# First probability transposes of an attention and expert-MLP kernel, cut into 64-row tiles and placed behind the scores

**Profiler page.** One profiled execution on the slowest core, in us unless ns is written; L12 is line 12 of the kernel. 1 busy time (PEld: TensorE's weight loads), 2 busy tenths in 40 slices (PEclk: granted clock), 3 DMA queues, 4 the chain that ended last, 5 costly groups with the idle time before them and its releaser, 6 DMA issues.

```text
span 399.7 us, 12550 instructions
## 1 busy us (share of the span) xinstructions
PE 376.0 (94%) x3730; PEld 336.9 (84%) x3730; DVE 344.8 (86%) x1138; ACT 219.9 (55%) x658; POOL 227.4 (57%) x339
## 2 busy tenths in 40 slices
PE   1777989999999999999999999999999999999995
PEld 1555878889989988889989988889988999999984
DVE  2887899999999999999999999999999999896751
ACT  2554566555565666555556666555556566655430
POOL 2513266666555566666555566666555566555552
PEclk9997999999999999999999999999999999999998
DMA  7712101111111111111111111111111111001000
GB/s 182 172 41 41 24 10 35 33 36 36 36 20 23 36 36 33 33 36 36 36 23 27 29 36 34 34 34 36 36 32 24 23 21 22 19 18 21 14 13 29
DMA packets 54869, 14.59 MB, mean 37 GB/s; under 512 B 44962, under 2 KB 54850, under 8 KB 54850
## 3 DMA queue, kind: packets, MB, share of 16 engines
q1 hardware_dynamic: 52130, 13.65, 15.8%
q10 hardware_dynamic: 2720, 0.71, 0.8%
HBM read 10.14 MB, written 4.19 MB: 36 GB/s over the span
## 4 chain that ended last, share of the span: by engine, by line
PE 87%; DVE 5%; issue 2%; SPq 2%; POOL 1%; DMA 1%; ACT 1%; POOLq 0%; DVEq 0%
PE U L388 12%; PE U L390 11%; PE U L389 11%; PE B L504 7%; PE B L365 7%; PE A L406 6%; PE A L405 6%; PE A L404 6%; PE B L397 5%; PE A L353 5%; PE A L374 4%; PE A L336 2%; PE A L477 2%; PE U L494 2%; DMA GU_raw<-in_L_ffn_gate_up_proj 1%
## 5 line engine op out<-in xcount | busy, mean ns | idle before, releaser
L388 PE MATMUL U<-WU_hi,X_hi 128*128 128x384 f32 (+1 forms) x256 | 96.3, 376 | 1.1 <-DVE X_lo L771 0.9
L389 PE MATMUL U<-WU_lo,X_hi 128*128 128x384 f32 (+1 forms) x256 | 87.4, 342 | 0.0
L390 PE MATMUL U<-WU_hi,X_lo 128*128 128x384 f32 (+1 forms) x256 | 87.4, 341 | 0.0
L830 POOL TENSOR_TENSOR GW<-GT,WG 128x384 f32<-128x384 f32 x64 | 52.9, 827 | 52.6 <-DVE WG L763 52.6
L550 ACT ACTIVATE GT<-U 128x192 f32<-128x192 f32 x128 | 42.8, 335 | 65.1 <-PE U L390 63.7
L796 POOL TENSOR_TENSOR rs<-ag,half 128x1 f32<-128x1 f32 x64 | 35.1, 549 | 62.8 <-DVE ag L618 62.8
L834 POOL TENSOR_TENSOR AW<-AU,GW 128x384 f32<-128x384 f32 x64 | 64.3, 1004 | 6.2
L543 ACT ACTIVATE PT<-B 128x512 f32<-128x512 f32 x64 | 38.9, 608 | 31.6 <-PE B L365 31.6
L406 PE MATMUL A<-DN_hi,AT_lo 128*128 128x256 f32 x192 | 54.4, 283 | 0.0
L404 PE MATMUL A<-DN_hi,AT_hi 128*128 128x256 f32 x192 | 54.4, 283 | 0.0
L405 PE MATMUL A<-DN_lo,AT_hi 128*128 128x256 f32 x192 | 54.3, 283 | 0.0
(11 more groups left out here) (81 smaller groups left out, 850.4 us busy)
## 6 DMA issues: line engine op xcount, KB each, us to landing
out<-X SPq DMA_DIRECT2D x32, 128.0 KB, 1.7
X<-in_x SPq DMA_DIRECT2D x28, 128.0 KB, 2.1
VB<-in_ctx SPq DMA_DIRECT2D x128, 16.0 KB, 2.1
GU_raw<-in_L_ffn_gate_up_proj SPq DMA_DIRECT2D x8, 192.0 KB, 4.6
CTX<-in_ctx SPq DMA_DIRECT2D x28, 32.0 KB, 1.8
DN_raw<-in_L_ffn_down_proj SPq DMA_DIRECT2D x8, 96.0 KB, 2.9
X<-in_x ACTq DMA_DIRECT2D x1, 256.0 KB, 2.9
WC_raw<-in_L_xattn_Wc ACTq DMA_DIRECT2D x4, 64.0 KB, 4.4
```

What stands on the lines that cost most here:

```text
L388: pe.matmul(o, X2_hi[:, k, :], WU_hi[:, k, cols], start=(k == 0), stop=False)
L389: pe.matmul(o, X2_hi[:, k, :], WU_lo[:, k, cols], start=False, stop=False)
L390: m = pe.matmul(o, X2_lo[:, k, :], WU_hi[:, k, cols], start=False, stop=(k == KC - 1))
L830: pool.tensor_tensor(GW[:, cols].rearrange("p (g i) -> p g i", i=I), GT[:, cols].rearrange("p (g i) -> p g i", i=I), WG[:, n * h:(n + 1) * ...
```

**Old kernel.**

| what | value |
|---|---|
| median of 3 executions | 400.97 us |
| lowest and highest | 399.67 and 402.11 us |
| the profiled execution: its own time | 401.46 us |
| the profiled execution: span in the trace | 399.7 us |
| TensorE busy, share of the span | 376.0 us, 94% |
| VectorE busy | 344.8 us, 86% |
| ScalarE busy | 219.9 us, 55% |
| GpSimd busy | 227.4 us, 57% |
| TensorE's share of the chain that ended last | 87% |
| mean granted clock of TensorE, share of full speed | 0.987 |

**Task.**

```python
# attention: 16 heads of 16 features in 4 groups; keys = values = ctx
scores = jnp.einsum('bghsd,bgtd->bghst', qh, kh) * scale
probs = jax.nn.softmax(scores, axis=-1)
out = jnp.einsum('bghst,bgtd->bghsd', probs, vh)
x = x + out.reshape(b, s, D_MODEL) @ Wc.T + bc          # q is layernorm(x)
# MLP on layernorm(x): router, then eight experts weighted by group
h = jnp.einsum('th,goh->tgo', x, gu)
gate, up = jnp.split(h, 2, axis=-1)
act = jax.nn.silu(gate) * up
y = jnp.einsum('tgi,ghi->tgh', act, dn)
out = jnp.einsum('tg,tgh->th', w_tg, y)
```

**Change tried.** The banks B0 and U1 become the two halves of one tensor BU of two banks. The first half of the probabilities, 128 rows by 512 columns, was transposed by four transposes of 128 rows; it is now transposed by eight of 64 rows each, the upper rows into the bank of B0 and the lower rows into the bank of U1, the bank of the odd up pieces. They are issued behind the scores instead of ahead of them. Their waits stay ahead of the scores, with one more, for the gated result of the odd up piece that used the bank last. The copy by ScalarE reads 256 columns from either bank and writes PT with the same layout as before. Up piece 1 of a step also waits for that copy.

```diff
-        B = [bank("B0"), bank("B1")]
-        U = [bank("U0"), bank("U1")]
+
+        BU = stack.enter_context(nc.psum_tensor("BU", [P, 2, 512], F32))
+        B = [BU[:, 0, :], bank("B1")]
+        U = [bank("U0"), BU[:, 1, :]]
+        FB = {(i, g): BU[:, i, g * S:(g + 1) * S] for i in range(2) for g in range(NG)}
...
-            def probs_t(p, b):
-                pe.wait_ge(probs, 2 * p + b + 1)
-                if b == 1:
-                    pe.wait_ge(pt_ready, 2 * p + 1)
-                elif not isinstance(p, int) or p >= 4:
+            def wait_first_probs(p):
+                pe.wait_ge(probs, 2 * p + 1)
+                if not isinstance(p, int) or p >= 4:
                     pe.wait_ge(a_lo, 2 * p - 6)
                 elif p > 0:
                     pe.wait_ge(pt_ready, 2 * p)
+                if not isinstance(p, int) or p > 2:
+                    pe.wait_ge(au_ready, 4 * p - 8)
+                else:
+                    pe.wait_ge(prep_lo, NU if p else NGU)
+
+            def first_probs_t(p):
+
                 for g in range(NG):
-                    m = pe.transpose(B[0][:, g * P:(g + 1) * P], PR[:, b, g * P:(g + 1) * P], ident[:, :])
+                    for i in range(2):
+                        rows = slice(S * i, S * i + S)
+                        m = pe.transpose(FB[i, g], PR[rows, 0, g * P:(g + 1) * P], ident[rows, rows])
+                m.then_inc(p_t, 1)
+
+            def second_probs_t(p):
+                pe.wait_ge(probs, 2 * p + 2)
+                pe.wait_ge(pt_ready, 2 * p + 1)
+                for g in range(NG):
+                    m = pe.transpose(BU[:, 0, g * P:(g + 1) * P], PR[:, 1, g * P:(g + 1) * P], ident[:, :])
                 m.then_inc(p_t, 1)
...
+                if j == 1 and (not isinstance(q, int) or q < PAIRS - 2):
+                    pe.wait_ge(pt_ready, 2 * q + 5)
                 o = U[j % 2][:, 0:WID[j]]
...
+                        pe.wait_ge(pt_ready, 1)
...
                 if v is not None:
-                    probs_t(v, 0)
+                    wait_first_probs(v)
                 if s is not None:
...
                     score_tiles(s)
+                if v is not None:
+                    first_probs_t(v)
                 prepare(prep[0])
...
                 if v is not None:
-                    probs_t(v, 1)
+                    second_probs_t(v)
...
             def p_evac(p, b):
                 act.wait_ge(p_t, 2 * p + b + 1)
-                act.activation(PT[:, b, :, :, :, :].rearrange("p gg hp b t -> p (gg hp b t)"), B[0][:, :],
-                               ACT.Copy).then_inc(pt_ready, 1)
+                if b == 0:
+                    act.activation(PT[:, b, :, :, :, :].rearrange("p gg hp b t -> p b (gg hp) t"),
+                                   BU[:, :, 0:D].rearrange("p b (g t) -> p b g t", t=S), ACT.Copy).then_inc(pt_ready, 1)
+                else:
+                    act.activation(PT[:, b, :, :, :, :].rearrange("p gg hp b t -> p (gg hp b t)"), BU[:, 0, :],
+                                   ACT.Copy).then_inc(pt_ready, 1)
```

**After the run.** Slower: a run takes 0.94% more time than it did.

The changed kernel takes 405.06 us (404.75 to 406.69), the kernel before 401.37 us beside it: a ratio of 1.0094, 95% interval 1.0075 to 1.0113. It is slower, by about 3.7 us.

The account below looks back on a forecast made before the run. The prediction took TensorE to bound the kernel. Halved transposes (0.44 to 0.22 us) less one extra shape change (about 0.17) gave 0.05 us a step, 32 times 1.6 us less: 399.4 us, range 394.0 to 403.0.

Parts of the forecast that it names:

- a sum over 32 equal steps: Whole kernel: time is what TensorE executes, the step of about 11.2 us repeating for all 32 pairs; 1.6 us less.
- the new wait ahead of the scores should cost nothing: TensorE, ahead of the scores: the added wait for the gated piece was put at no cost.
- 0.22 us less for the halved transposes: First probability transposes: rows and streamed columns halve, two run side by side, so 0.44 becomes 0.22 us a step.
- 0.17 more for one further change of tile shape: Between 32-row scores and the full array: 64-row tiles add one shape change, about 0.17 us a step.
- 0.05 less a step: Steady step on TensorE: net of halved transposes and the extra shape change, 32 times, 1.6 us less.
- the extra change of shape might be free: Rival, at the 64-row tiles: the extra change costs nothing, gain 7 us, time 394; no chance of its own given.
- weight loads of 128 columns might keep the eight tiles at 0.44 us: Rival, at the transposes: weight loads set the 0.11 us pace, so 406.4 us; slower by over 0.5% given 0.19.
- VectorE can follow: VectorE, idle for 0.78 us a step, was said to be able to follow so small a gain.

**Why the prediction was wrong.**

**The main cause.** The change made the kernel slower, 405.06 us against 401.37 (ratio 1.0094, 1.0075 to 1.0113), because TensorE idles in the pipeline's fill ahead of the scores of the second and the third step, and then runs the fill for longer at half pace, at which a matmul takes about twice as long. It idles because the odd up bank, which the new transposes use, is also a bank in which weights are prepared, so that new waits, first for the prepared up weights and then for all prepared weights, stand ahead of the scores. That was shown from two sides. With these waits moved behind the scores, and nothing else changed, the kernel took 399.9 us (400.7 for the kernel before, beside it). With the waits left where they are and five needless transposes put in front of each, so that TensorE works instead of idling, it took 399.58 us (401.5 for the kernel before, beside it). The idle time itself is only 1.22 + 1.09 = 2.3 us of the 5 us that the fill lost. Half pace is what comes on top, though its share was not measured by itself: in the traced executions the values of the first pair took 1.08 us after idling and 0.65 with the needless transposes, although the scores before them started within 0.1 us of each other.

**The step that failed: a sum over 32 equal steps.** The prediction multiplied one steady step by 32 and left the fill out. It said that the new wait ahead of the scores should cost nothing. For the gated result, which is what the wait is for in steady steps, that is right: no idle time appears there. Only at its first use, in the fourth pair, TensorE stands still for 0.84 us ahead of the scores, and it does not add to the delay: the output projections on either side of it come 5.19 and 5.07 us later than in the kernel before, which idles for 0.94 us elsewhere in that step. In the first three pairs the same lines of the diff wait for the prepared weights instead, and the prediction put nothing down for them. In the traces the full steps then begin about 5.0 us late, and by the end the later steps, each 0.047 us shorter (11.160 instead of 11.207), have given back only 1.3 us: the spans are 403.4 and 399.7 us, 3.7 apart.

**The net of a steady step was right, but not where it comes from.** The prediction had 0.22 us less for the halved transposes, 0.17 more for one further change of tile shape, and so 0.05 less a step. The step did get 0.047 us shorter. But with four whole transposes put behind the scores and no 64-row tiles at all it got just as short (11.152 us), and that kernel took 397.4 us, against 400.7 for the kernel before beside it. There the transposes add 0.59 and the up matmul behind them 0.19; with the eight half tiles it is 0.39 and 0.39. So, in the same place, the halving saves 0.20 us, the change of shape in front of the up matmul costs 0.20, and the tiles bring nothing. The 0.05 is the place: leaving the shape of the scores costs 0.20 us in front of the up matmul (0.39 against 0.19), but 0.15 in front of a transpose (0.59 against 0.44). The Trainium skill, "TensorEngine Tiling (Array Packing)", Key Properties, says that a change of tiling mode drains TensorE; the 0.15 to 0.20 us at each change here agree.

**The rivals that the prediction named.** That the extra change of shape might be free was wrong, as the 0.20 us show. That weight loads of 128 columns might keep the eight tiles at 0.44 us was wrong too: with the change of shape in front of them they take 0.39. The kernel became slower, but for a reason that the prediction did not name.

**That VectorE can follow was right.** Its busy time between 100 and 300 us went from 186.07 to 186.90 us, in proportion to the shorter step, and TensorE was never idle there.

**What stays open.** The waits alone, added to the kernel before, cost about 2.2 us (403.71 beside 401.5, ratio 1.0049), not 5. In the old order of work they leave TensorE idle for only 0.41 + 0.36 = 0.77 us, against 2.3 in the changed kernel; whether that difference is all that the new order adds was not taken apart. In the changed kernel TensorE also idles for 0.79 us ahead of the weight transposes of the down projection, until the first copy of the probabilities is done. That wait does not make the loss by itself, as it is still there in the two kernels that took 399.9 and 399.58 us. Nor is idling ahead of the scores the only way to half pace: in the traced execution of the kernel with the waits moved behind the scores, 402.56 us among 399.02 to 403.71, the fill ran at half pace without it. Why executions of one kernel differ in this was not found.

**What to carry to other kernels.**

Cost a change to a pipelined loop in three parts, fill, steady step and drain, and read the waits of the first few iterations on their own: a buffer that is shared with the setup waits for the setup there. Idle time of TensorE in a sparse stretch can cost more than its own length, because matmuls behind it can run at half pace: here 2.3 us of it went with a loss of 5.0 us, and 0.77 us with one of 2.2. A wait put behind independent work, or work put in front of it, avoided that here. Before splitting a matmul group into smaller tiles, count the changes of tile shape on either side, and try first whether the new place alone gives the gain.

**What the runs showed of the hardware.**

The granted clock of the trace does not tell the pace of TensorE in the fill. Windows of the changed kernel (the columns end with granted clock, DMA share and GB/s):

```profile
core 0: us, PE busy (x) PEld busy (x) DVE busy (x) ACT busy (x) POOL busy (x), PEclk, DMA share, GB/s
28.00:36.00 8.00, 5.55 (x49) 4.14 (x49) 4.80 (x12) 2.70 (x8) 0.92 (x3) 1.00 0.18 30
40.00:44.00 4.00, 3.06 (x11) 2.15 (x9) 2.53 (x7) 1.44 (x5) 1.30 (x3) 0.50 0.26 42
```

The output projection that starts at 31.36 us takes 2.08 us, and so does the next one, which starts at 42.31 us. In the second window the granted clock is 0.50, the lower of the two levels (1.2 of 2.4 GHz); in the first it is given as 1.00 and the matmuls go at the same half pace. In the full steps the timeline gives 1.03 us for the same four records. So the pace is better read from a matmul of known size. From 38 us on the granted clock reads 0.50, behind a stretch in which TensorE idled for 1.36, 1.09 and 0.78 us, and by 50 us it is back at 1.00. The Trainium skill, "TensorE: Matmul & The Clock Gate", HAM oscillation, says that waits between bursts of matmuls send TensorE back to the lower clock, so that the next burst starts slow; the fall at 38 us agrees. The half pace before that is no fall: the first scores of the changed kernel, at 9.05 us, take 1.16 us, as those of the second step do at 21.55, and those of the third take 0.70. The Trainium skill, "TensorE: Matmul & The Clock Gate", Seeing it yourself, warns that clock events in a trace can be unreliable, and the first window bears that out.
